# Splitting the lower half of slot 0 on even tiles, in a kernel for a recommendation tower

## The chip, the core and the metric

The kernel runs on one core of a Trainium2 chip. Five engines of that core work from queues of their own and meet only through semaphores: TensorE (PE in the profile), VectorE (DVE), ScalarE (ACT), GpSimd (POOL) and SyncE (SP), which here only issues transfers. The metric is the device time in microseconds (us), and lower is better. Three runs of the kernel before took 1024.07, 1024.37 and 1024.64 us.

## The reference

For 512 examples, 32 embeddings of 64 numbers each are gathered from 32 tables and stacked to `e` (512 x 32 x 64). Two interaction layers follow, then a small dense tower:

```python
def _cin_layer(h, x0, W, b):
    z = jnp.einsum('bhd,bmd->bhmd', h, x0).reshape(bsz, H * M, d)
    out = jnp.einsum('bcd,oc->bod', z, W) + b[None, :, None]
    return jax.nn.relu(out)
out0 = _cin_layer(e, e, W0, b0)                  # 32 x 32 products -> 128 outputs
direct1 = _cin_layer(out0[:, :64, :], e, W1, b1) # 64 x 32 products -> 128 outputs
z = sum over d of concat(out0[:, 64:, :], direct1)
h = relu([z, dense_ctx] @ W_top1 + b_top1); h = relu(h @ W_top2 + b_top2); y = h @ W_top3
```

Nearly all work is the second layer: for each example and each of 64 columns it forms 2048 products and multiplies them by a 2048 x 128 matrix.

## The kernel before

**Tiles.** The 512 examples are cut into 64 tiles of 8. In a tile a row of data has 8 x 64 = 512 columns. The 2048 products of the second layer are 16 blocks of 128 rows, kept in pairs: 8 slots of 128 x 1024, slot j with a lower half (index 0) and an upper half (index 1). DVE forms a slot by multiplying `s1` by `f1` (L577, `mult1`).

**Two ways to multiply a slot.** Products need more accuracy than TensorE's fp32r form gives. In the split form ACT rounds the slot to its high part (`z_hi`, L442, L444, L451), DVE or Pool subtracts it from the slot to get the low part (`z_lo`, L550 and L555 on DVE, L355 on Pool), and PE adds three fp32r matmuls per half: high by high, high by low weights, low by high weights (`split`, L683), six for a slot. In the exact form PE takes the slot in fp32 from `z1x` (L701, one instruction of the program for each half, which the trace records as two rows); neither ACT nor Pool has work then. Slots 1, 2, 4, 5 and 7 have their low part from Pool ("pool" slots), 3 and 6 from DVE ("vec" slots, by way of the PSUM tile `zv`). Slot 0 is exact on even tiles and split on odd ones, with the low part by DVE (`high_first` L451 on ACT, `low_first` L555 on DVE).

**Order and lead.** Each engine runs the same loop over steps, and the body of each is written out by hand; a step of the second layer works on tile t = i - 2 while the first layer works on tile i. Only semaphores hold the engines together, so ACT and DVE may be in a later step than PE. On PE a step is: four fp32 matmuls of the first layer (`pairs0`, L667), slot 0 (`first1`), one matmul that ends the first layer (`rest0`, L677), slots 1 to 7 (`split1`). PE raises `prod1_done` once for each slot, so eight times for a tile. On ACT a step is: `fixed1` (L411), on even steps `fixed4` (L391), `hidden` (L419), then on even steps `sums0` (L423), the rounding `z04` (L469), the high part of slot 7 of the tile before; on odd steps the high part of slot 7 of the tile before, `high_first`, `sums0`; then for both the high part of slots 1 and 2 together, of slot 3, `fixed0` (L385) and `sums1` (L430, eight activations that read the product of two tiles ago; their order differs by parity), the high part of slots 4 and 5, and that of slot 6. On Pool a step is: a small copy (L348), the low parts of slots 1 and 2, two gathers of embeddings (L335), the low parts of slots 4, 5 and 7.

**The tile that slot 0's high part shares.** `z1_hi[:, 0]` and `z1_lo[:, 0]` exist once. Before `high_first` overwrites them for the odd tile t it waits until PE has read them; in this kernel the last reader is the odd tile t - 2:

```python
if model > 1:
    act.wait_ge(prod1_done, C1 * (t - 2) + 1)
```

`C1` is 8, so the value says: slot 0 of tile t - 2 is done.

Of the kernel before, what the change touches and what calls it, by code (L numbers as in the profile page):

```python
# [7 lines left out]
ALU = mybir.AluOpType  # L8
ACT = mybir.ActivationFunctionType
# [15 lines left out]
C1 = F // G  # L25
LAG = 2
UNROLL = 4
FIRST = LAG + 2

GROUPS = [("exact", [0]), ("pool", [1, 2]), ("vec", [3]), ("pool", [4, 5]), ("vec", [6]), ("pool", [7])]  # L30
GN = len(GROUPS)
POOL_SLOTS = [j for kind, slots in GROUPS if kind == "pool" for j in slots]
VEC_SLOTS = [j for kind, slots in GROUPS if kind == "vec" for j in slots]
# [6 lines left out]
def dlrm_tower(nc, dense, ids, offsets, table, Wt1, bt1, Wt2, bt2, Wt3, W0, b0, W1, b1, eye, out):  # L40
# [15 lines left out]
    with ExitStack() as ctx:  # L56
# [113 lines left out]
        hi_pool_done = sem("hi_pool_done")  # L170
        hi_vec_done = sem("hi_vec_done")
        hi_first_done = sem("hi_first_done")
        lo0_done = sem("lo0_done")
        lo_pool_done = sem("lo_pool_done")
        lo_vec_done = sem("lo_vec_done")
# [151 lines left out]
        @block.gpsimd  # L327
        def _(pool):
            nc.gpsimd.memset(xn[:, :, :], 0.0).then_inc(xn_zero, 1)
            nc.gpsimd.memset(wtA[:, :], 0.0).then_inc(zeroed, 1)  # L330
            nc.gpsimd.memset(zA[:, :], 0.0).then_inc(zeroed, 1)
            pool.wait_ge(idx_ready, 1)

            def gather(indices, buf, j):
                pool.indirect_dma_start(  # L335
                    emb[:, buf, j, :], None, table,
                    bass.IndirectOffsetOnAxis(ap=indices.bitcast(U32), axis=0),
                ).then_inc(gathered[buf], 16)

            for t in range(UNROLL):  # L340
                for j in range(GJ):
                    gather(idx[:, t * GJ + j:t * GJ + j + 1], t, j)

            def body(i, model):
                if model + UNROLL < TILES:
                    buf = model % UNROLL
                    pool.wait_ge(stored[buf], landed(i, model, UNROLL, STORES))
                    nc.gpsimd.tensor_copy(idx_now[:, buf, :], idx[:, bass.ds((i + UNROLL) * GJ, GJ)]).then_inc(idx_copied, 1)  # L348
                    pool.wait_ge(idx_copied, i + 1)

                def low(k):
                    s = POOL_SLOTS[k]
                    g = [n for n in range(NG) if POOL_SLOTS[k] in GROUPS[POOL_GROUPS[n]][1]][0]
                    pool.wait_ge(hi_pool_done, NG * (i - LAG) + g + 1)
                    nc.gpsimd.tensor_tensor(z1_lo[:, s, :, :], z1[:, k, :, :], z1_hi[:, s, :, :].bitcast(F32),  # L355
                                            ALU.subtract).then_inc(lo_pool_done, 1)

                if model >= LAG:
                    low(0)
                    low(1)  # L360
                if model + UNROLL < TILES:
                    for j in range(GJ):
                        gather(idx_now[:, buf, j:j + 1], buf, j)
                if model >= LAG:
                    for k in range(2, NP):
                        low(k)

            steps(pool, body)

        @block.scalar  # L370
        def _(act):
# [62 lines left out]
            def high(t, model, g):  # L434
# [8 lines left out]
                else:  # L443
                    nc.scalar.activation(z1_hi[:, a, :, :], zv[:, :, :], ACT.Copy).then_inc(hi_vec_done, 1)  # L444

            def high_first(t, model):

                act.wait_ge(mult1_done, GN * t + 1)
                if model > 1:
                    act.wait_ge(prod1_done, C1 * (t - 2) + 1)  # L450
                nc.scalar.activation(z1_hi[:, 0, :, :], zv[:, :, :], ACT.Copy).then_inc(hi_first_done, 2)  # L451

            def body(i, model):
                t, mt = i - LAG, model - LAG
                pair = model % 2 == 0
                if mt >= 1:
                    fixed1(t, mt)
                if LAG <= model < TILES and pair:
                    fixed4(i)
                if 1 <= model <= TILES:  # L460
                    hidden(i - 1, model - 1)
                if pair:
                    if 1 <= model <= TILES:
                        sums0(i - 1)
                    if LAG <= model < TILES:
                        act.wait_ge(mult4_done, i)
                        if model > LAG:
                            act.wait_ge(prod0_done, 3 * i)
                        nc.scalar.activation(z04[:, :], f0[:, :], ACT.Copy).then_inc(hi0_done, 2)  # L469
                if mt >= 1:  # L470
                    high(t - 1, mt - 1, 5)
                if not pair:
                    if mt >= 0:
                        high_first(t, mt)
                    if 1 <= model <= TILES:
                        sums0(i - 1)
                if mt >= 0:
                    high(t, mt, 1)
                    high(t, mt, 2)
                if mt >= 2 and pair:  # L480
                    sums1(t - 2, mt - 2)
                if model + 1 < TILES:
                    fixed0(i + 1, model + 1)
                if mt >= 2 and not pair:
                    sums1(t - 2, mt - 2)
                if mt >= 0:
                    high(t, mt, 3)
                    high(t, mt, 4)

            steps(act, body)  # L490
            high(TILES - 1, TILES - 1, 5)
            for t in (TILES - 2, TILES - 1):
                act.wait_ge(sum1_done, t)
                sums1(t, t)
# [12 lines left out]
        def _(dve):  # L507
# [72 lines left out]
            def body(i, model):  # L580
                t, mt = i - LAG, model - LAG
                buf = model % 2
                first_of_pair = LAG <= model < TILES and model % 2 == 0
                if model < TILES:
                    dve.wait_ge(f0_done, i + 1)
                    for k in range(2):
                        dve.wait_ge(s0_in[buf][k], landed(i, model, 2, S0S))
                        if model > 0:
                            dve.wait_ge(prod0_done, 3 * (i - 1) + k + 1)
                        nc.vector.tensor_tensor(z0[:, k, :, :], s0[:, buf, 2 * k:2 * k + 2, :],  # L590
                                                f0[:, :].unsqueeze(1).broadcast_to([P, 2, N]), ALU.mult).then_inc(mult0_done, 1)
                if model < 2:
                    dve.wait_ge(xn_in[model], 16)
                    nc.vector.tensor_tensor(xn[:, model, :], xn[:, model, :], f0[0:H, :], ALU.mult).then_inc(multn_done, 1)
                if model == 0:
                    weights_low()
                if mt >= 1:
                    low(t - 1, 1)

                def mult4():  # L600
                    dve.wait_ge(f4_done, i)
                    nc.vector.tensor_tensor(f0[:, :], z4p[:, :], f0[:, :], ALU.mult).then_inc(mult4_done, 2)
                def low0():
                    dve.wait_ge(hi0_done, i)
                    nc.vector.tensor_tensor(z04[H:P, :], f0[H:P, :], z04[H:P, :].bitcast(F32), ALU.subtract).then_inc(lo0_done, 2)

                if mt < 0:
                    return
                dve.wait_ge(f1_done, t + 1)
                dve.wait_ge(s1_in[mt % 2][0], landed(t, mt, 2, S1S))  # L610
                mult1(t, mt, 0)
                if first_of_pair:
                    mult4()
                mult1(t, mt, 1)
                if first_of_pair:
                    low0()
                if mt % 2 == 1:
                    low_first(t)
                    dve.wait_ge(lo_first_done, t + 1)
                elif mt > 0:  # L620
                    dve.wait_ge(lo_vec_done, NV * t)
                mult1(t, mt, 2)
                dve.wait_ge(s1_in[mt % 2][1], landed(t, mt, 2, S1S))
                mult1(t, mt, 3)
                low(t, 0)
                dve.wait_ge(lo_vec_done, NV * t + 1)
                mult1(t, mt, 4)
                mult1(t, mt, 5)

            steps(dve, body)  # L630
# [3 lines left out]
        def _(pe):  # L634
# [52 lines left out]
            def first1(t, model):  # L687
# [9 lines left out]
                    return  # L697
                for j in range(NE):
                    pe.wait_ge(mult1_done, GN * t + j + 1)
                    for h in range(2):  # L700
                        last = nc.tensor.matmul(out1[:, model % 2, :], w1x[:, j, h, :], z1x[:, j, h, :],  # L701
                                                start=(j == 0 and h == 0), stop=False)
                    last.then_inc(prod1_done, 1)

            def top_of_zA():
                pe.wait_ge(m_in, 16 * 7)
# [4 lines left out]
            def split1(t, model):  # L711
                for j in range(NE, C1):
                    if j in VEC_SLOTS:
                        pe.wait_ge(lo_vec_done, NV * t + VEC_SLOTS.index(j) + 1)
                    else:
                        pe.wait_ge(lo_pool_done, NP * t + POOL_SLOTS.index(j) + 1)
                    split(t, model, j, j == C1 - 1)

            def select1():

# [67 lines left out]
```

## Time and profile before

| what | value |
|---|---|
| median of three runs | 1024.37 us |
| the profiled execution | 1026.21 us, of which the span from first to last instruction is 1024.4 us |
| PE busy | 995.0 us (97%) |
| DVE busy | 965.1 us (94%) |
| ACT busy | 937.7 us (92%) |
| POOL busy | 896.1 us (87%) |
| Pool idle until ACT's high part (L442) | 69.3 us, 69 times, the longest 24.4 us at the start |

PE's rows overlap, since a matmul's row shows it from its start to its modelled end while the next has begun. The cost of a matmul is therefore read from one start to the next. A row with "x8" merges eight records. The loop shows in the trace as pairs of steps, an even tile and an odd one, of 30.13 us each.

### The profile page before, as it was taken

What the parts mean: (1) busy time and instruction counts of PE and PEld (TensorE: products, weight loads), DVE (VectorE), ACT (ScalarE), POOL (GpSimd) and SP (SyncE); (2) the same over time, 40 slices, a digit from 0 to 9 for tenths busy, and PEclk for the clock granted to TensorE, in tenths of its full rate; (3) what the DMA queues carried; (4) which work ended last, traced back from release to release, by engine and by line L of the source; (5) the groups of instructions that cost most, each with busy time, mean ns of one, the idle gap of its engine ahead of it and who ended that gap; (6) DMA issues with size and microseconds to landing.
All of it is one profiled execution on the core that took longest, in us unless ns stands there. A gap on an engine that the chain in (4) does not pass through costs nothing. (4 is left out here: it accounts for less than half of the span.)

```text
span 1024.4 us, 17102 instructions
## 1 busy us (share of the span) xinstructions
PE 995.0 (97%) x3653; PEld 685.8 (67%) x3653; DVE 965.1 (94%) x790; ACT 937.7 (92%) x2673; POOL 896.1 (87%) x515
## 2 busy tenths in 40 slices
PE   4699999999999999999999999999999999999999
PEld 2266676677667667667667766766776676676674
DVE  4699999999999999999999999999999999999990
ACT  2589999999999999999999999999999999999993
POOL 5289999999999999999999999999999999997882
PEclk8899999999999999999999999999999999999999
DMA  7988889888889888888888878898788888888530
GB/s 241 367 264 272 275 313 325 280 288 281 279 283 318 312 276 286 276 295 283 325 305 260 299 258 295 309 322 291 273 289 269 289 318 310 279 292 290 185 77 1
DMA packets 101107, 282.98 MB, mean 276 GB/s; under 512 B 16369, under 2 KB 33521, under 8 KB 84578
## 3 DMA queue, kind: packets, MB, share of 16 engines
q1 hardware_dynamic: 96034, 278.55, 78.7%
q0 software_dynamic: 4096, 4.20, 1.6%
q10 hardware_dynamic: 960, 0.03, 0.1%
q8 instruction: 6, 0.10, 0.0%
q14 instruction: 11, 0.09, 0.0%
HBM read 241.31 MB, written 8.39 MB: 244 GB/s over the span
## 5 line engine op out<-in xcount | busy, mean ns | idle before, releaser
L355 POOL TENSOR_TENSOR z_lo<-z,z_hi 128x1024 fp32r<-128x1024 f32 x320 | 762.2, 2407 | 75.3 <-ACT z_hi L442 69.3
L683 PE MATMUL out<-z_hi,w_hi 128*128 128x512 f32 x960 | 395.5, 412 | 3.3 <-POOL z_lo L355 1.7
L683 PE MATMUL out<-z_hi,w_lo 128*128 128x512 f32 x960 | 379.5, 395 | 0.0
L683 PE MATMUL out<-z_lo,w_hi 128*128 128x512 f32 x960 | 379.5, 395 | 0.0
L577 DVE TENSOR_TENSOR z<-s,f 128x2048 f32<-128x2048 f32 (+1 forms) x192 | 369.8, 1926 | 1.0
L442 ACT ACTIVATE z_hi<-z 128x2048 fp32r<-128x2048 f32 (+1 forms) x192 | 311.9, 1640 | 3.5 <-DVE z L577 1.9
L667 PE MATMUL out<-z,w0x 128*128 128x512 f32 x512 | 234.9, 602 | 13.7 <-issue 8.2
L683 PEld LDWEIGHTS out<-z_hi,w_hi 128*128 128x128 f32 x960 | 180.5, 188 | 67.1 <-issue 15.1
L683 PEld LDWEIGHTS out<-z_hi,w_lo 128*128 128x128 f32 x960 | 180.6, 188 | 48.1 <-issue 7.7
L683 PEld LDWEIGHTS out<-z_lo,w_hi 128*128 128x128 f32 x960 | 180.4, 188 | 43.4
L577 DVE TENSOR_TENSOR zv<-s,f 128x1024 f32<-128x1024 f32 x160 | 196.6, 1229 | 5.7
L667 PEld LDWEIGHTS out<-z,w0x 128*128 128x128 f32 x512 | 98.6, 193 | 115.7 <-issue 110.2
L590 DVE TENSOR_TENSOR z<-s,f 128x1024 f32<-128x1024 f32 x128 | 150.3, 1215 | 13.4 <-DMA s<-x_dram 8.6
L550 DVE TENSOR_TENSOR z_lo<-zv,z_hi 128x1024 fp32r<-128x1024 f32 x128 | 156.1, 1220 | 3.6 <-ACT z_hi L444 3.6
L430 ACT ACTIVATE junk<-out,b_sb 128x64 f32<-128x64 f32 x512 | 152.4, 332 | 5.6 <-PE out L683 5.6
L423 ACT ACTIVATE junk<-out,b_sb 64x64 f32<-64x64 f32 x512 | 151.2, 308 | 1.6
L335 POOL DMA_INDIRECT emb<-in_tables,idx_now x120 | 116.3, 969 | 27.3 <-issue 20.9
L444 ACT ACTIVATE z_hi<-zv 128x1024 fp32r<-128x1024 f32 x128 | 133.5, 1043 | 2.2 <-DVE zv L577 1.4
L430 ACT ACTIVATION_READ_ACCUMULATOR junk<-out,b_sb (+1 forms) x512 | 115.6, 226 | 0.0
L423 ACT ACTIVATION_READ_ACCUMULATOR junk<-out,b_sb (+1 forms) x512 | 101.6, 198 | 0.0
L411 ACT ACTIVATE f<-hid 128x1024 f32<-128x1024 f32 x63 | 68.0, 1079 | 0.3 <-DVE z L577 0.2
L701 PE MATMUL out<-z1x,w1x 128*128 128x512 f32 x128 | 60.2, 592 | 0.0
(80 smaller groups left out, 433.3 us busy)
## 6 DMA issues: line engine op xcount, KB each, us to landing
s<-x_dram SPq DMA_DIRECT2D x128, 1024.0 KB, 8.1
s<-x_dram SPq DMA_DIRECT2D x128, 512.0 KB, 5.5
hid<-hid SPq DMA_DIRECT2D x126, 256.0 KB, 6.2
x<-x_dram SPq DMA_DIRECT2D x64, 256.0 KB, 3.8
x_dram<-emb SPq DMA_DIRECT2D x64, 128.0 KB, 3.4
x4p<-x_dram SPq DMA_DIRECT2D x124, 64.0 KB, 2.3
z4p<-x_dram SPq DMA_DIRECT2D x124, 64.0 KB, 2.2
emb<-in_tables,idx_now POOLq DMA_INDIRECT x120, 6.4
```

Source lines behind the costliest of these rows:

```text
L335: pool.indirect_dma_start(emb[:, buf, j, :], None, table, bass.IndirectOffsetOnAxis(ap=indices.bitcast(U32), axis=0),).then_inc(gathered[b ...
L355: nc.gpsimd.tensor_tensor(z1_lo[:, s, :, :], z1[:, k, :, :], z1_hi[:, s, :, :].bitcast(F32), ALU.subtract).then_inc(lo_pool_done, 1)
L411: nc.scalar.activation(f1[:, :, :], hid4[:, model % 2, :, :], ACT.Copy).then_inc(f1_done, 1)
L423: done = nc.scalar.activation(junk[H:P, 0, r, :], out0[H:P, r * D:(r + 1) * D], ACT.Relu, bias=b0_sb[H:P, :], accum_out=zA[H:P, bass.ds(t ...
L430: done = nc.scalar.activation(junk[:, 1, r, :], out1[:, model % 2, r * D:(r + 1) * D], ACT.Relu, bias=b1_sb[:, :], accum_out=zB[:, bass.ds ...
L442: nc.scalar.activation(z1_hi[:, a:a + n, :, :], z1[:, k:k + n, :, :], ACT.Copy).then_inc(hi_pool_done, 1)
L444: nc.scalar.activation(z1_hi[:, a, :, :], zv[:, :, :], ACT.Copy).then_inc(hi_vec_done, 1)
L550: nc.vector.tensor_tensor(z1_lo[:, a, :, :], zv[:, :, :], z1_hi[:, a, :, :].bitcast(F32), ALU.subtract).then_inc(lo_vec_done, 1)
L577: nc.vector.tensor_tensor(dst, s1[:, mt % 2, j:j + n, :].unsqueeze(2).broadcast_to([P, n, 2, N]), f1[:, :, :].unsqueeze(1).broadcast_to([P ...
L590: nc.vector.tensor_tensor(z0[:, k, :, :], s0[:, buf, 2 * k:2 * k + 2, :], f0[:, :].unsqueeze(1).broadcast_to([P, 2, N]), ALU.mult).then_in ...
L667: last = nc.tensor.matmul(out0[:, :], w0x[:, 2 * k + h, :], z0[:, k, h, :], start=(k == 0 and h == 0), stop=False)
L683: last = nc.tensor.matmul(out1[:, model % 2, :], w[:, j, h, :], z[:, j, h, :], start=(j == 0 and h == 0 and n == 0), stop=(stop and h == 1 ...
```

## The change

On even tiles the lower half of slot 0 is multiplied in the split form, and only the upper half stays fp32. ACT gets one more rounding of 128 x 512 for each even tile (`high_half`), Pool one more subtraction of 128 x 512, between the low parts of slots 5 and 7, and PE three fp32r matmuls after slot 5 (`HALF_AT = 5`) in place of one fp32 matmul at slot 0. These three matmuls read `z1_hi[:, 0, 0]`, so `high_first` of the odd tile now waits for seven rises of `prod1_done` of the even tile ahead of it. Besides, the two last groups change places: DVE forms slot 7 before slot 6. The calls on ACT are renumbered to match, so that its order of slots stays as it was.

```diff
-GROUPS = [("exact", [0]), ("pool", [1, 2]), ("vec", [3]), ("pool", [4, 5]), ("vec", [6]), ("pool", [7])]
+HALF_AT = 5
+GROUPS = [("exact", [0]), ("pool", [1, 2]), ("vec", [3]), ("pool", [4, 5]), ("pool", [7]), ("vec", [6])]
...
 Pool, body:
-                    for k in range(2, NP):
-                        low(k)
+                    low(2)
+                    low(3)
+                    if model % 2 == 0:
+                        pool.wait_ge(hi_half_done, i - LAG + 2)
+                        nc.gpsimd.tensor_tensor(z1_lo[:, 0, 0, :], z1x[:, 0, 0, :], z1_hi[:, 0, 0, :].bitcast(F32),
+                                                ALU.subtract).then_inc(lo_half_done, 2)
+                    low(4)
...
 Activation:
+            def high_half(t, model):
+                act.wait_ge(mult1_done, GN * t + 1)
+                if model > 0:
+                    act.wait_ge(prod1_done, C1 * (t - 1) + 1)
+                nc.scalar.activation(z1_hi[:, 0, 0, :], z1x[:, 0, 0, :], ACT.Copy).then_inc(hi_half_done, 2)
+
             def high_first(t, model):
                 act.wait_ge(mult1_done, GN * t + 1)
-                if model > 1:
-                    act.wait_ge(prod1_done, C1 * (t - 2) + 1)
+                act.wait_ge(prod1_done, C1 * (t - 1) + HALF_AT + 2)
                 nc.scalar.activation(z1_hi[:, 0, :, :], zv[:, :, :], ACT.Copy).then_inc(hi_first_done, 2)
...
+                    if mt >= 0:
+                        high_half(t, mt)
                 if mt >= 1:
-                    high(t - 1, mt - 1, 5)
+                    high(t - 1, mt - 1, 4)
...
                     high(t, mt, 3)
-                    high(t, mt, 4)
+                    high(t, mt, 5)
...
 Vector, body:
                 low(t, 0)
+                mult1(t, mt, 4)
                 dve.wait_ge(lo_vec_done, NV * t + 1)
-                mult1(t, mt, 4)
                 mult1(t, mt, 5)
...
 Tensor, first1 (even tiles) and split1:
                     pe.wait_ge(mult1_done, GN * t + j + 1)
-                    for h in range(2):
-                        last = nc.tensor.matmul(out1[:, model % 2, :], w1x[:, j, h, :], z1x[:, j, h, :],
-                                                start=(j == 0 and h == 0), stop=False)
-                    last.then_inc(prod1_done, 1)
+                    nc.tensor.matmul(out1[:, model % 2, :], w1x[:, j, 1, :], z1x[:, j, 1, :],
+                                     start=(j == 0), stop=False).then_inc(prod1_done, 1)
...
                     split(t, model, j, j == C1 - 1)
+                    if j == HALF_AT and model % 2 == 0:
+                        pe.wait_ge(lo_half_done, t + 2)
+                        for w, z in [(w1_hi, z1_hi), (w1_lo, z1_hi), (w1_hi, z1_lo)]:
+                            nc.tensor.matmul(out1[:, model % 2, :], w[:, 0, 0, :], z[:, 0, 0, :], start=False, stop=False)
```


PE, an even step inside the loop, from the end of the first layer's pairs; `out1` is the second layer's sum, `z1x` slot 0 in fp32. Before:

```order
135 L693 REGISTER_ALU
136 L699 ISA [waits sum1_done]
137 L701 MATMUL out1<-z1x,w1x 128x512 [waits mult1_done]
138 L701 MATMUL out1<-z1x,w1x 128x512
139 L677 MATMUL out0<-z04,w04 128x512 [waits lo0_done]
```

After, the same place, and then the end of slot 5 and the start of slot 6 of the same step:

```order
137 L709 REGISTER_ALU
138 L715 ISA [waits sum1_done]
139 L716 MATMUL out1<-z1x,w1x 128x512 [waits mult1_done]
140 L693 MATMUL out0<-z04,w04 128x512 [waits lo0_done]
```

```order
175 L699 MATMUL out1<-z1_lo,w1_hi 128x512
176 L735 MATMUL out1<-z1_hi,w1_hi 128x512 [waits lo_half_done]
177 L735 MATMUL out1<-z1_hi,w1_lo 128x512
178 L735 MATMUL out1<-z1_lo,w1_hi 128x512
179 L728 REGISTER_ALU
180 L699 MATMUL out1<-z1_hi,w1_hi 128x512 [waits lo_vec_done]
```

One fp32 matmul has gone from the head of the step, and three fp32r matmuls stand between slots 5 and 6.

ACT, an even step, between the rounding `z04` and the high part of slots 1 and 2. Before:

```order
62 L468 REGISTER_ALU [waits mult4_done]
63 L469 ACTIVATE z<-f 128x512 [waits prod0_done]
64 L437 ISA
65 L439 ISA [waits mult1_done]
66 L442 ACTIVATE z_hi<-z 128x1024 [waits prod1_done]
```

After:

```order
63 L482 REGISTER_ALU [waits mult4_done]
64 L483 ACTIVATE z<-f 128x512 [waits prod0_done]
65 L456 REGISTER_ALU
66 L458 ISA [waits mult1_done]
67 L459 ACTIVATE z_hi<-z1x 128x512 [waits prod1_done]
68 L445 ISA
69 L447 ISA [waits mult1_done]
70 L450 ACTIVATE z_hi<-z 128x1024 [waits prod1_done]
```

The new rounding (L459) stands ahead of the high part of slot 7 of the odd tile before (L442 before, L450 after). In the odd step `high_first` keeps its place; only the value that it waits for differs.

## Rows read from the trace of the kernel before

**Rows 1.** Windows view, 14 pairs: us; busy PE, PEld, DVE, ACT, POOL; clock, DMA, GB/s
```profile
106.85:528.65 421.80, 421.80 (x1569) 294.24 (x1569) 418.57 (x323) 406.27 (x1164) 391.46 (x225) 1.00 0.84 292
```

**Rows 2.** Timeline of PE, tiles 30 and 31: start, us, line, output and inputs, count
```profile
499.96 3.60 PE L667 MATMUL out<-z,w0x 128*128 128x512 f32 x8
503.39 1.88 PE L701 MATMUL out<-z1x,w1x 128*128 128x512 f32 x4
...
505.35 0.39 PE L683 MATMUL out<-z_hi,w_hi 128*128 128x512 f32 x1
...
513.74 0.40 PE L683 MATMUL out<-z_hi,w_hi 128*128 128x512 f32 x1
...
515.14 3.59 PE L667 MATMUL out<-z,w0x 128*128 128x512 f32 x8
...
520.19 0.40 PE L683 MATMUL out<-z_hi,w_hi 128*128 128x512 f32 x1
...
528.59 0.49 PE L683 MATMUL out<-z_hi,w_hi 128*128 128x512 f32 x1
```

**Rows 3.** Timeline of ACT, same stretch: it works on tiles 31 and 32
```profile
505.55 0.68 ACT L419 ACTIVATE hid<-out,b_sb 64x512 f32<-64x512 f32 x1 [0.41 <-PE out L677]
...
507.72 1.03 ACT L451 ACTIVATE z_hi<-zv 128x1024 fp32r<-128x1024 f32 x1 [0.54 <-DVE zv L577]
...
511.25 1.92 ACT L442 ACTIVATE z_hi<-z 128x2048 fp32r<-128x2048 f32 x1
...
514.64 0.31 ACT L430 ACTIVATE junk<-out,b_sb 128x64 f32<-128x64 f32 x1
...
516.96 1.95 ACT L442 ACTIVATE z_hi<-z 128x2048 fp32r<-128x2048 f32 x1
...
524.34 0.60 ACT L469 ACTIVATE z<-f 128x512 fp32r<-128x512 f32 x1
524.97 2.87 ACT L442 ACTIVATE z_hi<-z 128x1024 fp32r<-128x1024 f32 x2
```

**Rows 4.** Timeline of POOL, same stretch: tiles 30, 31 and 32
```profile
498.71 4.72 POOL L355 TENSOR_TENSOR z_lo<-z,z_hi 128x1024 fp32r<-128x1024 f32 x2 [0.18 <-POOL idx_now L348]
...
505.84 7.15 POOL L355 TENSOR_TENSOR z_lo<-z,z_hi 128x1024 fp32r<-128x1024 f32 x3
...
526.10 2.42 POOL L355 TENSOR_TENSOR z_lo<-z,z_hi 128x1024 fp32r<-128x1024 f32 x1 [0.87 <-ACT z_hi L442]
...
528.83 4.72 POOL L355 TENSOR_TENSOR z_lo<-z,z_hi 128x1024 fp32r<-128x1024 f32 x2 [0.18 <-POOL idx_now L348]
```

**Rows 5.** Timeline of DVE, same stretch: tile 31
```profile
509.66 1.22 DVE L555 TENSOR_TENSOR z_lo<-zv,z_hi 128x1024 fp32r<-128x1024 f32 x1
...
514.26 1.22 DVE L550 TENSOR_TENSOR z_lo<-zv,z_hi 128x1024 fp32r<-128x1024 f32 x1
515.52 1.23 DVE L577 TENSOR_TENSOR zv<-s,f 128x1024 f32<-128x1024 f32 x1
516.66 1.21 DVE L577 TENSOR_TENSOR z<-s,f 128x1024 f32<-128x1024 f32 x1
```

**Rows 6.** Timeline of PE, first tile's slot 5
```profile
57.01 0.50 PE L683 MATMUL out<-z_hi,w_hi 128*128 128x512 f32 x1 [0.64 <-POOL z_lo L355]
```

**Rows 7.** Timeline of PE, after the last product
```profile
1006.45 1.02 PE L709 MATMUL out<-zA,wtA 128*128 128x512 f32 x2
```

**Rows 8.** Timeline of PE, the last long idle stretch of the start
```profile
42.48 2.90 PE L667 MATMUL out<-z,w0x 128*128 128x512 f32 x3 [7.68 <-issue]
```

**Rows 9.** Windows view around it; the figure before the DMA share is the granted clock
```profile
34.00:38.00 4.00, 0.80 (x2) 0.00 (x0) 2.21 (x2) 0.00 (x0) 0.00 (x0) 0.96 1.06 261
38.00:42.00 4.00, 0.00 (x0) 0.00 (x0) 2.71 (x2) 3.36 (x17) 0.00 (x0) 0.50 1.04 426
44.00:46.00 2.00, 2.00 (x3) 0.67 (x2) 1.97 (x2) 1.84 (x2) 0.91 (x1) 0.50 1.00 381
...
48.00:50.00 2.00, 2.00 (x7) 0.80 (x6) 1.97 (x3) 1.52 (x2) 1.85 (x2) 1.00 1.05 432
```

More of the change, by code:

```diff
@@ L172, in dlrm_tower @@
         hi_first_done = sem("hi_first_done")
+        hi_half_done = sem("hi_half_done")
+        lo_half_done = sem("lo_half_done")
         lo0_done = sem("lo0_done")
@@ L487, in body @@
                     high(t, mt, 3)
-                    high(t, mt, 4)
+                    high(t, mt, 5)
             steps(act, body)
-            high(TILES - 1, TILES - 1, 5)
+            high(TILES - 1, TILES - 1, 4)
             for t in (TILES - 2, TILES - 1):
```

## The prediction

> **What bounds the kernel now.** I read the windows view of the loop first, then the timelines of the four engines over one pair of steps. In 421.80 us, 14 pairs, so 30.13 us each, PE is busy for all of it and DVE for 418.57 [rows 1]: both pace the loop, and the clock is 1.00. On PE the reader is to see three prices. Eight rows of the first layer, four fp32 matmuls, take 503.39 - 499.96 = 3.43 us, so 0.857 each. The 42 fp32r matmuls of slots 1 to 7 take 515.14 - 505.35 = 9.79 us, so 0.233 each, 1.40 for a slot. PE stalls only at slot 7 of the odd tile, whose first row is 0.49 long instead of 0.39, for some 0.1 us [rows 2]. Pool has one wait in the pair that is more than its own overhead: 0.87 us, until ACT has the high part of slot 7 of the odd tile [rows 4].
>
> What decides this change is how far the engines stand apart. PE begins slot 7 of even tile 30 at 513.74 [rows 2]; call that moment T, and every time below counts from it. Slot 6 is then done: T is when `prod1_done` has its seventh rise. ACT started `high_first` of tile 31 at 507.72 [rows 3], 6.0 us ahead of T. DVE took its low part at 509.66 [rows 5], also ahead. Both run a good third of a step ahead of PE.
>
> **The change part by part.**
>
> *PE.* Each even tile loses one fp32 matmul, 0.857, and gains three of 0.233, 0.70: 0.157 less, 5.0 us over 32 tiles. That is the gain, if nothing else moves.
>
> *DVE.* Slot 7's product waits on nothing of the subtraction ahead of it, while slot 6's started 1.26 us after it (514.26 to 515.52) against 1.14 from one product to the next (515.52 to 516.66) [rows 5]. The swap gives 0.12 a step, 0.24 a pair. ACT takes slot 6's high part 2 us after its product now, so its arriving 1.1 later costs nothing.
>
> *Pool.* One more subtraction of 128 x 512. No row has it; three of 128 x 1024 take 7.15 [rows 4], so half of one is 1.19. It could be as little as 1.0, or 1.4 with an overhead of its own; I take 1.19. Ahead of it Pool has 0.87 of waiting per pair, so by itself it would make Pool the bound with 30.13 - 0.87 + 1.19 = 30.45 us a pair.
>
> *ACT.* One rounding of 128 x 512. The rounding `z04` of the same size lasts 0.60 and the next starts 0.63 after it [rows 3]; consecutive ones can overlap by 0.1, so 0.5 to 0.63, and I take 0.58. It stands ahead of slot 7's high part, for which Pool waits already.
>
> *The wait of `high_first`.* Before, it asked for slot 0 of tile t - 2, long done. Now it asks for slots 0 to 6 of tile t - 1, the even tile that PE is working on. ACT would reach it at T - 6.0 and is held to T + 0.2 (as `hidden` starts at 505.55, 0.20 after the matmul that follows the one it waits for [rows 2, 3]). Behind it in ACT's queue stand `sums0`, the high parts of slots 1 to 6 of the odd tile, `fixed0`, `sums1`, and in the next step the high part of slot 7; Pool's whole odd step waits for those, DVE for `high_first` itself. PE waits for Pool and for `sums1`. So all three engines that run ahead are tied to T, once a pair, and a pair is then as long as the longest way from one T to the next:
>
> - ACT starts `high_first` at 0.2. From there to slot 7's high part is 524.97 - 507.72 = 17.25 with no idle time in it that goes away, plus 0.58 for the new rounding, and Pool starts 526.10 - 524.97 = 1.13 later [rows 3, 4]: 19.16.
> - Is Pool free by then? Its first subtraction of the odd step starts at 0.2 + (511.25 - 507.72) + 1.92 + 0.1 = 5.8, two subtractions and two gathers take 505.84 - 498.71 = 7.13, two more 4.77 [rows 3, 4]: 17.7. It waits 1.4.
> - Pool from slot 7's low part to the next step's start, 528.83 - 526.10 = 2.73; two subtractions and gathers, 7.13; slots 4 and 5, 4.77 [rows 4]: 19.16 + 14.63 = 33.79.
> - PE starts slot 5 of the even tile 0.06 later and loses 0.10 as stalled matmuls do [rows 2, 6], then slot 5, the three new matmuls and slot 6: 15 x 0.233 = 3.50. Next T: 37.45.
>
> Pool's half subtraction is done at 33.79 + 1.19 = 34.98, before PE needs it at 35.35, so it lies beside slot 5. Other ways round are shorter. PE by itself, held at slot 7 of the odd tile until 19.16 + 2.42 + 0.16 = 21.74, needs 1.40 + 3.43 + 0.86 + 0.23 + 5.60 for slots 1 to 4, 1.40, 0.70 and 1.40 more: 36.76. DVE and ACT have some 6 us idle each. So 37.45 - 30.13 = 7.3 us more a pair; PE's 0.157 and DVE's 0.24 are hidden in PE's and DVE's idle time.
>
> **The sum**, against the profiled execution's span of 1024.4. In tile 0 PE starts slot 5 at 57.01, held by Pool [rows 6], which now starts 0.58 later: first T at 57.59 + 0.10 + 3.50 = 61.2. From T of tile 0 to that of tile 56: 28 x 37.45 = 1048.6, so 1109.8. The next two pairs lack gathers on Pool's even step and go by PE: 2 x 36.8 = 73.6, so 1183.4. The last one has no first layer on PE and no `fixed0`, `fixed4` and `z04` on ACT: by the same count about 33.0, so 1216.4. From there to the last product: ACT 3.3, five subtractions of 2.37, PE's wait, and slot 7, or PE's own row of slots behind `sums1`: about 17.7. From the last product to the end 1024.4 - 1006.45 = 17.95 [rows 7]. Span 1252. The profiled execution is 1.8 longer than its span, so 1254; the median shown is 1024.37, about the span, so I forecast a median of 1252 us.
>
> **Rivals.**
>
> *The clock falls.* PE stands idle from 4.83 (slot 7 and the next pairs, 1.40 + 3.43) until `sums1` is done, 0.2 + 516.96 - 507.72 = 9.45, for 4.6 us in each pair. In the trace the clock is 0.96 in the 4 us in which PE stops, 0.50 in the next 4, still 0.50 at 44 to 46 after PE resumed at 42.48, and 1.00 from 48 on [rows 8, 9]: PE ran at 1.2 GHz for at least 3.5 and at most 5.5 us of work, which would lose half of that, 1.8 to 2.7. PE has 2.1 us before slot 7 of the odd tile (its own work gets there at 9.45 + 0.16 + 43 x 0.233 = 19.6, against 21.7) and 0.7 more before slot 5, so one fall is hidden. With a second fall in a pair 2.7 shows: 30 x 2.7, so 1333. The Trainium skill (TensorE: Matmul & The Clock Gate, section HAM oscillation) describes a kernel whose bursts of matmuls, parted by waits, each begin at the lower clock, so that the loss comes with every burst and not once; by that rule the fall comes each pair, and no row here has a gap of this length to tell it. Chance 7%.
>
> *Pool reaches slot 7 without waiting*, should ACT get through `sums0` and `sums1` faster: the pair is 1.4 shorter, 28 x 1.4 = 40, so 1212. The rows show no such slack on ACT. 4%.
>
> *The engines shift against each other and only Pool's extra work counts.* If `high_first` could come 6 us later at no cost, the pair would be 30.45: 31 x 0.32 = 10, so 1034. Against it: PE reaches slot 1 of the odd tile 520.19 - 513.74 = 6.45 after T, while Pool's low part can't be there before 5.8 + 2.4 = 8.2, and every later slot is later still. 3%.
>
> *Faster.* The lead is a mere surplus, Pool's half subtraction costs under 0.87, and PE's 5.0 us stay: 1019. The point at which it decides is ACT reaching `high_first` after T, not 6.0 ahead of it. 2%. A result within 0.2%, which is about what a measurement tells from no change, has 1%. Some other wait in the tied loop that I have not seen has 3%, most likely longer.
>
> **How the numbers follow.** The forecast has 80%. Its own range comes from the unknown prices along the way: ACT's rounding by -0.08 to +0.05, the hand-overs between engines by 0.1 each at five places, so half a microsecond a pair, 15 us either way. The rivals near it widen that to 1232 to 1274. Faster by over 0.2% 0.02, within 0.01, slower 0.97.
>
> **What would show it.** `high_first` waits for PE's product, some 5 to 7 us each of 32 times, in the waits view; pairs of 37 to 38 us; PE busy near 80% of the loop, with a gap of 4 to 5 us ahead of slot 0 of odd tiles, released by `sums1`, and small ones at slots 5 and 7, released by Pool; Pool waiting 1 to 2 us at slot 7 of odd tiles. A pair near 30 us, or no wait at `high_first`, would prove the reading wrong; a granted clock below 0.9 would speak for the first rival.

## The result and the profile after

The changed kernel takes 1251.83 us (median of 4 runs, 1250.63 to 1252.31) against 1024.51 us for the kernel before, timed beside it. The ratio is 1.222, with a 95% interval of 1.2206 to 1.2235. The forecast was 1252.

The engines' busy time, from the page of the changed kernel (busy us, share of the span, instructions):

```profile
span 1249.9 us, 17364 instructions
PE 1073.4 (86%) x3685; PEld 699.2 (56%) x3685; DVE 966.7 (77%) x790; ACT 948.9 (76%) x2705; POOL 931.2 (75%) x547
```

DVE, ACT and Pool do nearly the work they did, spread over 225 us more. The waits view of the changed kernel (who waited for whom; us in total, times, longest) says where it went:

```profile
POOL z_lo L358 <- ACT z_hi L450: 257.7, 69, 23.1
ACT z_hi L465 <- PE out L699: 247.1, 32, 7.9
...
DVE z_lo L571 <- ACT z_hi L465: 194.3, 32, 6.2
PEld out L699 <- POOL z_lo L358: 95.3, 119, 2.2
PE out L683 <- ACT junk L431: 65.5, 28, 2.4
```

The second line is `high_first` (L465 now) waiting for PE's product of the even tile ahead, all 32 times, 7.7 us each. Before, the same instruction waited 0.54 for DVE [rows 3]. The third line is DVE waiting behind it, and most of the first is Pool doing the same: it was 69.3 us before.

One pair on ACT (timeline: start, us, engine, line, operation, shapes, count, idle time before and its releaser). The two rows of L465 are one pair apart:

```profile
581.94 1.03 ACT L465 ACTIVATE z_hi<-zv 128x1024 fp32r<-128x1024 f32 x1 [7.85 <-PE out L699]
...
599.14 0.63 ACT L459 ACTIVATE z_hi<-z1x 128x512 fp32r<-128x512 f32 x1
599.68 2.85 ACT L450 ACTIVATE z_hi<-z 128x1024 fp32r<-128x1024 f32 x2
...
619.33 1.03 ACT L465 ACTIVATE z_hi<-zv 128x1024 fp32r<-128x1024 f32 x1 [7.87 <-PE out L699]
```

The pair lasts 37.39 us here, where it was 30.13 [rows 1]. The new rounding moves what follows by 599.68 - 599.14 = 0.54. Pool in the same pair:

```profile
600.80 2.42 POOL L358 TENSOR_TENSOR z_lo<-z,z_hi 128x1024 fp32r<-128x1024 f32 x1 [1.48 <-ACT z_hi L450]
603.18 0.17 POOL L351 COPY idx_now<-idx 128x2 int32 x1
603.54 4.72 POOL L358 TENSOR_TENSOR z_lo<-z,z_hi 128x1024 fp32r<-128x1024 f32 x2 [0.18 <-POOL idx_now L351]
...
610.66 4.76 POOL L358 TENSOR_TENSOR z_lo<-z,z_hi 128x1024 fp32r<-128x1024 f32 x2
615.37 1.28 POOL L372 TENSOR_TENSOR z_lo<-z1x,z_hi 128x512 fp32r<-128x512 f32 x1
```

And PE:

```profile
585.67 3.70 PE L683 MATMUL out<-z,w0x 128*128 128x512 f32 x8 [2.33 <-ACT junk L431]
591.36 0.62 PE L699 MATMUL out<-z_hi,w_hi 128*128 128x512 f32 x1 [1.98 <-ACT junk L438]
591.77 0.63 PE L699 MATMUL out<-z_hi,w_lo 128*128 128x512 f32 x1
...
603.28 0.50 PE L699 MATMUL out<-z_hi,w_hi 128*128 128x512 f32 x1
...
615.47 0.50 PE L699 MATMUL out<-z_hi,w_hi 128*128 128x512 f32 x1 [0.40 <-POOL z_lo L358]
```

The long way round can be read off these rows (each number is a difference of two starts). ACT starts `high_first` at 581.94; 18.86 later Pool starts slot 7 of the odd tile (600.80); 14.67 later PE starts slot 5 of the even tile (615.47); 3.86 later ACT starts the next `high_first` (619.33). Together 37.39. The forecast had 18.96, 14.69 with the hand-over, and 3.80: 37.45.

### The profile page after: what moved, and what is told of

Its sections match the earlier page's. It is cut to its first block, busy times and chain, and to the rows that moved or that the text cites. A ratio compares the mean times of both kernels' runs of the same rounds, so it can differ in the third digit from the quotient of the medians.

```text
span 1249.9 us, 17364 instructions
## 1 busy us (share of the span) xinstructions
PE 1073.4 (86%) x3685; PEld 699.2 (56%) x3685; DVE 966.7 (77%) x790; ACT 948.9 (76%) x2705; POOL 931.2 (75%) x547
## 4 chain that ended last, share of the span: by engine, by line
POOL 56%; issue 31%; PE 6%; ACT 4%; DMA 2%; DVE 1%; POOLq 1%; SPq 0%; ACTq 0%; DVEq 0%
POOL z_lo L358 43%; POOL emb L338 9%; PE out L699 4%; POOL z_lo L372 3%; ACT junk L431 1%; ACT z_hi L450 1%; POOL idx_now L351 1%; DMA z4p<-x_dram 1%; PE f L768 1%; PE out L683 1%; ACT junk L438 1%; DMA x_dram<-emb 0%; DMA emb<-in_tables,idx 0%; ACT z_hi L452 0%; SPq L273 0%
## 5 line engine op out<-in xcount | busy, mean ns | idle before, releaser
L683 PE MATMUL out<-z,w0x 128*128 128x512 f32 x512 | 272.1, 681 | 82.8 <-ACT junk L431 65.5
L450 ACT ACTIVATE z_hi<-z 128x2048 fp32r<-128x2048 f32 (+1 forms) x192 | 312.0, 1641 | 1.3 <-DVE z L593 0.6
L683 PEld LDWEIGHTS out<-z,w0x 128*128 128x128 f32 x512 | 108.3, 217 | 216.6 <-issue 213.9
L465 ACT ACTIVATE z_hi<-zv 128x1024 fp32r<-128x1024 f32 x32 | 32.9, 1027 | 247.1 <-PE out L699 247.1
L571 DVE TENSOR_TENSOR z_lo<-zv,z_hi 128x1024 fp32r<-128x1024 f32 x32 | 39.2, 1224 | 194.3 <-ACT z_hi L465 194.3
L566 DVE TENSOR_TENSOR z_lo<-zv,z_hi 128x1024 fp32r<-128x1024 f32 x128 | 156.0, 1219 | 26.7 <-ACT z_hi L452 26.7
L606 DVE TENSOR_TENSOR z<-s,f 128x1024 f32<-128x1024 f32 x128 | 152.8, 1214 | 22.7 <-PE out L683 14.3
L438 ACT ACTIVATE junk<-out,b_sb 128x64 f32<-128x64 f32 x512 | 151.9, 328 | 7.1 <-PE out L699 7.1
L431 ACT ACTIVATE junk<-out,b_sb 64x64 f32<-64x64 f32 x512 | 150.7, 307 | 1.6
L452 ACT ACTIVATE z_hi<-zv 128x1024 fp32r<-128x1024 f32 x128 | 132.8, 1037 | 4.7 <-DVE zv L593 3.9
L438 ACT ACTIVATION_READ_ACCUMULATOR junk<-out,b_sb (+1 forms) x512 | 114.2, 223 | 0.0
L431 ACT ACTIVATION_READ_ACCUMULATOR junk<-out,b_sb (+1 forms) x512 | 101.5, 198 | 0.0
```

What stands on the lines that cost most here:

```text
L431: done = nc.scalar.activation(junk[H:P, 0, r, :], out0[H:P, r * D:(r + 1) * D], ACT.Relu, bias=b0_sb[H:P, :], accum_out=zA[H:P, bass.ds(t ...
L438: done = nc.scalar.activation(junk[:, 1, r, :], out1[:, model % 2, r * D:(r + 1) * D], ACT.Relu, bias=b1_sb[:, :], accum_out=zB[:, bass.ds ...
L450: nc.scalar.activation(z1_hi[:, a:a + n, :, :], z1[:, k:k + n, :, :], ACT.Copy).then_inc(hi_pool_done, 1)
L566: nc.vector.tensor_tensor(z1_lo[:, a, :, :], zv[:, :, :], z1_hi[:, a, :, :].bitcast(F32), ALU.subtract).then_inc(lo_vec_done, 1)
L571: nc.vector.tensor_tensor(z1_lo[:, 0, :, :], zv[:, :, :], z1_hi[:, 0, :, :].bitcast(F32), ALU.subtract).then_inc(lo_first_done, 2)
L683: last = nc.tensor.matmul(out0[:, :], w0x[:, 2 * k + h, :], z0[:, k, h, :], start=(k == 0 and h == 0), stop=False)
```

## The experiments

Each kernel was timed beside the kernel before. "Own tiles" below means that the high and the low part of the half have tiles `zh` and `zl`, so that `high_first` can wait as it did before.

**e2: the wait alone.** The kernel before with this edit only:

```diff
-                if model > 1:
-                    act.wait_ge(prod1_done, C1 * (t - 2) + 1)
+                act.wait_ge(prod1_done, C1 * (t - 1) + 7)
```

> The kernel before, with nothing changed but the wait of high_first: seven rises of prod1_done of the even tile ahead instead of one of the tile before that. My theory: ACT is tied to PE's slot 6; the longest way from one T to the next is PE's own behind slot 7 of the odd tile, 18.6 + 2.4 + 0.2 + 15.2 = 36.3 us, so about 1219 us. Rival, the added work and not the wait makes the changed kernel slow: 1024 us.

Measured: 1223.97 us, ratio 1.194 (1.191 to 1.196). Pairs are 36.4 us (`fixed4` at 545.28, 581.63, 617.99), where 36.3 was expected. The waits view of this kernel shows the same wait as after, with no new work anywhere:

```profile
ACT z_hi L450 <- PE out L682: 217.4, 32, 6.9
```

So about 200 of the 227 us come with the wait by itself.

**e1: the half without the wait.** The changed kernel with own tiles. `high_half` writes `zh` now, and waits until PE's three matmuls of tile t - 2 have read it:

```diff
+        zh = sb("zh", [P, N], F32R)
+        zl = sb("zl", [P, N], F32R)
...
-                act.wait_ge(prod1_done, C1 * (t - 1) + HALF_AT + 2)
+                if model > 1:
+                    act.wait_ge(prod1_done, C1 * (t - 2) + 1)
                 nc.scalar.activation(z1_hi[:, 0, :, :], zv[:, :, :], ACT.Copy).then_inc(hi_first_done, 2)
```

> The changed kernel, with the half's high and low part in two tiles of their own, so that high_first waits for slot 0 of tile t-2 again; room for them is made by laying the selection matrix, the identity and y over tiles that are idle then. My theory, the wait is the whole loss and behind it Pool becomes the bound: pairs of 30.45 to 30.5 us, Pool without waits, about 1035 us. Rival A, the added work on Pool is hidden: PE's gain stays, about 1019 us. Rival B, the new instructions on ACT and the three late matmuls cost by themselves: above 1100 us.

Measured: 1043.85 us, ratio 1.0179 (1.0162 to 1.0196). 208 of the 227 us are gone, so the wait is the loss. But the pair is 30.75 us (`fixed4` at 560.06, 590.80, 621.57), not 30.5, and Pool still waits in it, for ACT:

```profile
596.79 2.43 POOL L361 TENSOR_TENSOR z_lo<-z,z_hi 128x1024 fp32r<-128x1024 f32 x1 [0.27 <-ACT z_hi L453]
```

Pool was not alone the bound.

**e7: the same without Pool's half subtraction.**

```diff
-                    if model % 2 == 0:
-                        pool.wait_ge(hi_half_done, i - LAG + 2)
-                        nc.gpsimd.tensor_tensor(zh_lo, z1x[:, 0, 0, :], zh_hi.bitcast(F32),
-                                                ALU.subtract).then_inc(lo_half_done, 2)
...
-                        pe.wait_ge(lo_half_done, t + 2)
-                        for w, z in [(w1_hi, zh_hi), (w1_lo, zh_hi), (w1_hi, zh_lo)]:
+                        pe.wait_ge(hi_half_done, t + 2)
+                        for w, z in [(w1_hi, zh_hi), (w1_lo, zh_hi), (w1_hi, zh_hi)]:
```

> The first experiment (tiles of their own) without Pool's half subtraction; the third of the three matmuls reads the high part again, so the low part of that half is left out of the result. PE and ACT do the same work as in the first experiment. My theory, Pool's 1.24 us is what lengthens the pair there: the pair falls from 30.77 to 30.1 or below, 1020 to 1024 us. Rival, ACT's new rounding ahead of slot 7's high part and the three late matmuls lengthen it: 1035 us or more.

Measured: 1039.18 us, ratio 1.0141 (1.0126 to 1.0155); the pair is 30.62. My theory fell: taking 1.24 us of work from Pool gave back only 0.13 a pair. Pool simply waited longer, 1.41 in place of 0.27 for the same subtraction. These rows of e7 show what holds the pair, first DVE and ACT, then Pool, then PE:

```profile
616.53 1.22 DVE L606 TENSOR_TENSOR z<-s,f 128x1024 f32<-128x1024 f32 x1 [0.50 <-PE out L683]
```

```profile
617.85 0.60 ACT L398 ACTIVATE f<-x4p 128x512 f32<-128x512 f32 x1
```

```profile
593.22 2.42 POOL L361 TENSOR_TENSOR z_lo<-z,z_hi 128x1024 fp32r<-128x1024 f32 x1 [1.41 <-ACT z_hi L449]
```

```profile
607.90 0.50 PE L699 MATMUL out<-z_hi,w_hi 128*128 128x512 f32 x1 [0.42 <-POOL z_lo L361]
...
612.90 3.59 PE L683 MATMUL out<-z,w0x 128*128 128x512 f32 x8
```

They close a loop. DVE's second product of the first layer waits for PE's pairs (616.53). ACT's `fixed4` needs that product (617.85, 1.32 later). Taking the pair's 30.62 off to stay in the same turn, ACT's `fixed4` stands at 587.23, and Pool gets slot 7's high part at 593.22, 5.99 later. Pool reaches slot 5's low part and PE starts slot 5 at 607.90, 14.68 later. PE ends its next pairs and releases DVE at 616.53, 8.63 later. 1.32 + 5.99 + 14.68 + 8.63 = 30.62. Pool's half subtraction, between slots 5 and 7, isn't on this loop; ACT's rounding (0.54) and the three late matmuls (0.70) are. Without those two it would be 29.38 us by this sum, less than the 30.13 of the kernel before, so that it would not show there. The loop is read from rows; the next experiment takes one of the two off it, and none was run that takes off the late matmuls.

**e10: ACT's rounding taken off the loop.** The kernel of e1, with `high_half` moved:

```diff
-                    if mt >= 0:
-                        high_half(t, mt)
...
                     high(t, mt, 1)
                     high(t, mt, 2)
+                    if mt % 2 == 0:
+                        high_half(t, mt)
```

> The first experiment (own tiles, half split on every even tile) with the same move of ACT's rounding. By the loop through four engines its 30.72 us shrink by 0.54 and Pool's own work of 30.50 us is the bound, its wait for slot 7's high part gone: about 1036 us against 1043.9. Rival, the place of the rounding does not matter: 1044 us.

Measured: 1033.41 us, ratio 1.0086 (1.0070 to 1.0101), 10.4 less than e1, by one instruction's place, and some 3 less than expected. The pair is 30.41 us (`fixed4` at 553.35, 583.78, 614.20), and now Pool has no wait but its own overhead:

```profile
615.12 7.14 POOL L361 TENSOR_TENSOR z_lo<-z,z_hi 128x1024 fp32r<-128x1024 f32 x3
622.22 0.18 POOL L354 COPY idx_now<-idx 128x2 int32 x1
622.57 4.72 POOL L361 TENSOR_TENSOR z_lo<-z,z_hi 128x1024 fp32r<-128x1024 f32 x2 [0.18 <-POOL idx_now L354]
```

The three subtractions of the odd tile (615.12) run on end to end, where one waited 0.87 before [rows 4]. This is the Pool-bound kernel that the prediction priced at 30.45 us a pair and 1034 us.

**e6 and e9: the half on every fourth tile.** Own tiles; e6 keeps ACT's rounding in its place, e9 moves it as in e10. The core of the edit to e1:

```diff
-                    if model % 2 == 0:
-                        pool.wait_ge(hi_half_done, i - LAG + 2)
+                    if (model - LAG) % 4 == 0:
+                        pool.wait_ge(hi_half_done, i - LAG + 4)
...
+                    for h in ((1,) if model % 4 == 0 else (0, 1)):
+                        last = nc.tensor.matmul(out1[:, model % 2, :], w1x[:, j, h, :], z1x[:, j, h, :],
```

> The half in tiles of its own as in the first experiment, but split on every fourth tile only, the other even tiles exact as before, and the swap kept. My theory: Pool's work is 29.26 + 0.62 = 29.88 us a pair, DVE's 29.88, PE's 29.96: about 1019 to 1022 us, faster than both kernels. Rival, the loop through all four engines that made the first experiment's pair 30.77 us in place of Pool's 30.5 costs here too, in every second pair: (30.77 + 30.1) / 2, so about 1034 us.

Measured: 1038.35 us, ratio 1.0129 (1.0114 to 1.0143). Two pairs take 61.1 us. The rival was the right one, and even a little low (1034).

> The sixth experiment (own tiles, split on every fourth tile) with ACT's rounding of the half moved behind its high part of slot 3, off the way to slot 7's high part. My new theory is a loop through four engines, once a pair: PE's pairs of the first layer in the odd step, DVE's second product of the first layer, ACT from fixed4 to slot 7's high part, Pool from slot 7 of the odd tile to slot 5 of the even one, PE from slot 5 over the three late matmuls to its next pairs. It is 30.62 us with rounding and late matmuls on it, and by that 29.38 without them. With the rounding off it, 30.08, below the 30.13 of before: two pairs take about 60.1 instead of 61.1 us, and the time is 1021 to 1025 us. Rival, the place of the rounding does not matter: 1038 us.

Measured: 1029.32 us, ratio 1.0044 (1.0030 to 1.0058). 9.0 us less than e6, as the loop says of its direction. But two pairs still take 60.6 us and not 60.1, and the kernel is slower than before. In the pair without a split half, Pool waits 0.90 for slot 7's high part although all new work is in the other pair. So the expectation of 1021 to 1025 us failed: the loop has the direction right, as e10 shows too, but it isn't all that holds the pair once the rounding is off it. What holds that pair at 30.4 I have not settled.

**e3: the half early.** The changed kernel, shared tile and all, with the half's subtraction at the head of Pool's even step and the matmuls after slot 1:

```diff
-HALF_AT = 5
+HALF_AT = 1
...
                 if model >= LAG:
+                    if model % 2 == 0:
+                        pool.wait_ge(hi_half_done, i - LAG + 2)
+                        nc.gpsimd.tensor_tensor(z1_lo[:, 0, 0, :], z1x[:, 0, 0, :], z1_hi[:, 0, 0, :].bitcast(F32),
+                                                ALU.subtract).then_inc(lo_half_done, 2)
                     low(0)
```

> The changed kernel, with Pool's half subtraction at the head of its even step and the three matmuls after slot 1, so that high_first waits for slot 2 and not slot 6. My theory: T comes 5.6 us earlier in PE's step; the way from there by slot 7 of the odd tile is 21.7 + 9.4 = 31.2 us, so the pair is 31.2 us and the time about 1057 us. Rival, what costs is that ACT is tied to PE at all and not where: about 1250 us.

Measured: 1056.48 us, ratio 1.0304 (1.0283 to 1.0324), pairs of 31.16 us (`fixed4` at 534.75, 565.86, 597.09, 628.23). Forecast were 31.2 and 1057. Asking for slot 2 in place of slot 6, 5.6 us earlier on PE, gives 6.2 us a pair back. What costs most is how late the awaited product is: e3 still waits for the even tile ahead, and is only 12.6 us above e1, which does not.

**e4 and e8: `sums1` off the way.** The changed kernel with `sums1` ahead of `high_first` on odd steps, where ACT idles for 7.9 us anyway; e8 besides undoes the swap on DVE.

```diff
                 if not pair:
+                    if mt >= 2:
+                        act.wait_ge(sum1_done, t - 2)
+                        sums1(t - 2, mt - 2)
                     if mt >= 0:
                         high_first(t, mt)
...
-                if mt >= 2 and not pair:
-                    sums1(t - 2, mt - 2)
```

> The changed kernel, with sums1 ahead of high_first on ACT's odd step, where ACT idles. My theory: sums1 leaves the way from T to slot 7's high part, which is 2.3 us shorter, Pool's own work then sets 17.75 in place of 19.16, the pair is 36.0 us, and the time about 1210 us; PE no longer idles ahead of slot 0 of the odd tile and the granted clock stays near 1.00. Rival, the clock's fall in each pair costs time too: the pair shrinks by more than 1.4 us, by up to 1.7 more, and the time is below 1190 us.

Measured: 1236.29 us, ratio 1.206 (1.203 to 1.208); the pair is 36.86 us, 0.5 shorter and not 1.4. Neither side of the expectation held. Nor did the clock stay near 1.00: PE's gap ahead of slot 0 of the odd tile is gone in all pairs, but the mean granted clock is 0.968, against 0.958 in the changed kernel. Taking 2.3 us off ACT's way uncovered another way just behind it, through DVE: ACT's `fixed4` in e4 waits for DVE's product of the first layer.

```profile
626.46 0.60 ACT L399 ACTIVATE f<-x4p 128x512 f32<-128x512 f32 x1 [0.37 <-DVE z L607]
```

> The fourth experiment (sums1 ahead of high_first) with DVE's old order, slot 6 ahead of slot 7. Theory: the 1.24 us that ACT waits there for slot 6's product come from the swap, which makes it 1.13 us later, and they are why the pair was 36.86 and not 36.0 us; without it the pair is 36.0 to 36.2 and the time about 1212 us. Rival, ACT waits for the first layer's products of DVE instead, the pair stays at 36.8 and the time at 1236 us.

Measured: 1238.48 us, ratio 1.208 (1.206 to 1.210); the pair is 37.01 us. The rival was right: with the old order slot 6's product comes sooner, but DVE reaches the first layer later, and ACT waits there 1.29 in place of 0.37:

```profile
628.33 0.60 ACT L399 ACTIVATE f<-x4p 128x512 f32<-128x512 f32 x1 [1.29 <-DVE z L607]
```

From `high_first` to `fixed4` it is 12.36 us in e4 and 12.49 in e8, and 594.80 - 581.94 = 12.86 in the changed kernel, where ACT sets it. DVE's way was 0.5 us behind.

**e5: the swap alone.**

```diff
-GROUPS = [("exact", [0]), ("pool", [1, 2]), ("vec", [3]), ("pool", [4, 5]), ("vec", [6]), ("pool", [7])]
+GROUPS = [("exact", [0]), ("pool", [1, 2]), ("vec", [3]), ("pool", [4, 5]), ("pool", [7]), ("vec", [6])]
...
                 low(t, 0)
-                dve.wait_ge(lo_vec_done, NV * t + 1)
                 mult1(t, mt, 4)
+                dve.wait_ge(lo_vec_done, NV * t + 1)
                 mult1(t, mt, 5)
```

> The kernel before, with only the swap: DVE forms slot 7 ahead of slot 6. My theory: DVE gains 0.24 us a pair, PE's own work of 30.04 us is then the bound and the 0.1 us stall of PE goes, so about 1021 to 1022 us. Rival, the stall at slot 7 of the odd tile hangs on ACT and not on DVE: 1024 us, no change.

Measured: 1022.28 us over 10 runs, ratio 0.9975 (0.9965 to 0.9984): faster than both kernels, by 0.25%. The pair is 30.05 us (`fixed4` at 607.85, 637.91, 667.95), and the expectation put PE's own work at 30.04. In the waits view PE's weight loads wait for Pool 4.2 us in total, against 10.9 in the kernel before, and `hidden` on ACT waits for PE longer than before (12.2) and `high_first` for DVE less (18.0):

```profile
ACT hid L419 <- PE out L677: 16.8, 31, 0.6
ACT z_hi L451 <- DVE zv L577: 11.6, 29, 1.3
```

## Why the prediction came out, and where its steps were off

- *The wait is the loss.* Shown by both halves of the test: e2 has the wait alone and 1224 us, e1 has all the rest and 1044.
- *The long way round, 37.45 us a pair.* Measured from one `high_first` to the next: 36.85 for the first, 37.35 to 37.40 over the 27 pairs of the middle, then 36.73, 36.72 and 32.98 where 36.8, 36.8 and 33.0 were forecast. ACT's rounding was 0.54 and not 0.58. e3 moved the awaited product and its pair came out as the same count gives it. e4 did not: I had listed DVE only as having some 6 us idle, without counting its way from `high_first` to `fixed4`. That step of the prediction was thin. It did no harm to the sum, because that way was shorter by 0.5 us, far less than the margin the words suggest.
- *PE's gap.* I wrote that PE idles 4.6 us ahead of slot 0 of the odd tile, released by `sums1`. This step failed: the rows show two gaps, 2.33 ahead of the first layer's pairs, released by `sums0` (L431), and 1.98 ahead of slot 0, released by `sums1` (L438). I had missed that PE's pairs wait for `sums0`, which now stands behind `high_first` too. The end of the second gap was right, 591.36 - 581.94 = 9.42 after `high_first` where 9.25 was counted, so the pair did not change.
- *The clock.* It falls in most pairs, as the first rival had it, but once in a pair, and not in each. In the pair shown above PE's matmuls start 0.43 apart after the second gap instead of 0.233 (591.36, 591.77), and the granted clock is 0.53 from 591.36 to 594.76. That is its lower level, 1.2 GHz, for 3.4 us. An earlier pair has the low clock behind the first gap, so that the first layer takes 5.39 and the second gap shrinks to 0.29; another has both gaps and no fall at all:

```profile
212.06 5.39 PE L683 MATMUL out<-z,w0x 128*128 128x512 f32 x8 [2.34 <-ACT junk L431]
217.74 0.50 PE L699 MATMUL out<-z_hi,w_hi 128*128 128x512 f32 x1 [0.29 <-ACT junk L438]
...
436.22 3.70 PE L683 MATMUL out<-z,w0x 128*128 128x512 f32 x8 [2.36 <-ACT junk L431]
441.90 0.50 PE L699 MATMUL out<-z_hi,w_hi 128*128 128x512 f32 x1 [1.98 <-ACT junk L438]
```

  The windows view of these three pairs, from `high_first` to `high_first`, and of the slow stretch (us; busy PE, PEld, DVE, ACT, POOL; clock, DMA share, GB/s):

```profile
208.33:245.70 37.37, 33.01 (x114) 21.37 (x114) 29.96 (x23) 29.39 (x85) 29.04 (x17) 0.95 0.76 235
432.49:469.87 37.38, 31.29 (x114) 20.80 (x114) 29.95 (x23) 29.38 (x85) 29.07 (x17) 1.00 0.75 235
581.94:619.33 37.39, 32.59 (x114) 22.00 (x114) 29.95 (x23) 29.37 (x84) 29.06 (x17) 0.95 0.77 235
591.36:594.76 3.40, 3.40 (x8) 2.62 (x9) 3.40 (x4) 3.40 (x3) 2.93 (x4) 0.53 0.43 135
```

  Of the 31 stretches from one `high_first` to the next, 25 have a mean clock of 0.95 and six of 1.00, four of these in a row from 395.13 to 544.58. The four last 37.35 to 37.38, the 23 others of the middle, with a fall, 37.35 to 37.40, so the trace itself shows that a fall costs nothing in these pairs. The rows say why: PE still stalls for Pool at 603.28 and at 615.47. The Trainium skill (TensorE: Matmul & The Clock Gate, section HAM oscillation) describes a kernel whose bursts of matmuls each begin at the lower clock, and pay for it each time. This trace agrees on the fall in 25 of the 31 stretches and not in the other six, and not on the price, since here another engine had to be awaited anyway. In e2, where PE's own way sets the pair by the count, a fall shows a little: 36.34 us in the pair from 131.99, with the fall behind the first gap, and 36.56 in the one from 168.33, with the fall behind the second.
- *PE busy near 80%* was off: 31.29 of 37.38 us, 84%, in a pair without a fall and 88% in the one from 208.33. PE's work counted from start to start is 80% as forecast (30.04 less 0.16, of 37.38); the busy column also counts each stalled matmul to its modelled end, and slow matmuls. `high_first` waits 7.7 us on average, more than the 5 to 7 named.
- *Pool alone at 30.45 us a pair.* Right as a bound (e10: 30.41), but not the next bound behind the wait: the pairs of e1 and e7 are 30.6 to 30.8, which I put down to the loop through four engines, and the prediction did not have it. The rival of 1034 us would have missed by 10 us, had it been the case.
- *DVE's gain from the swap*, 0.24 a pair, is real only where DVE paces: e5 took 0.08 of it (30.13 to 30.05), until PE's own 30.04 set the pair.
- *The ends.* The first T came 2 us sooner than counted (`high_first` at 59.36), the 28 pairs behind it took 1105.14 - 59.36 = 1045.8 us and not 1048.6, and the last stretch took 38.3 us from `high_first` where about 35.5 was counted. In that stretch PE waits 5.71 us and then starts ten matmuls some 0.43 apart, with no stall for Pool behind them: about 2 us of clock that are not hidden, and that the sum put at nothing.
- *From span to median.* The sum gave a span of 1252, and the measured one is 1249.9. The prediction took the median to be about the span, because the profiled execution of the kernel before, 1026.21, was slower than its median. In the changed kernel the median is 1.9 above the span. The two errors are opposite, so that the median agrees within 0.2 us by luck; the sum itself was 2 us off, 0.2%.

The sum was this close because one mechanism outweighs all the rest, and its length is a sum of rows that the change left as they were.

## What to carry to other kernels

A wait's price isn't read from how long it will last, but from how far the waiting engine ran ahead and what is queued behind it: count the longest way from the awaited instruction round to its next occurrence, through every engine, and compare it with the period. When a buffer is to be read later than before, look for who overwrites it: the split half with three matmuls at slot 5 cost 18 us with tiles of its own, and sharing their operand with the next tile 208 us more. When several engines are busy for 93% of the loop or more, as here, list the loops next in length as well; an instruction of 0.54 us cost 10 us more in one place than in another.

## What the hardware showed that I had not expected

- The same gaps on PE led to a low clock in some pairs and not in others: behind 2.34 us of idle time the first layer took 5.39 us at 212.06 and 3.70 at 436.22 (2.36 of idle time). In the pairs shown the low clock lasted 3.4 us. I had expected it, if at all, from one gap of 4.6 us.
- A subtraction of 128 x 512 on Pool takes 1.28 us, and the next starts 1.24 after it, against 2.36 to 2.39 for 128 x 1024: a little over half.
